# Layer 0 attention: the scores are made one unit ahead on TensorE

**Trace summary.** How to read it: one execution, slowest core, us unless ns; L and a number is a source line. 1 busy time by engine, 2 the same in 40 slices (tenths; PEclk the granted TensorE clock), 3 DMA queues, 4 the chain that set the end, 5 groups by cost and what they waited for, 6 DMA issues and landing times. The chain is left out here.

```text
span 3565.3 us, 70512 instructions
## 1 busy us (share of the span) xinstructions
PE 2737.2 (77%) x17730; PEld 1978.2 (55%) x17730; DVE 2380.0 (67%) x8156; ACT 1817.9 (51%) x4276; POOL 1096.7 (31%) x1397
## 2 busy tenths in 40 slices
PE   4888888643766739999999578849688888889585
PEld 2555555432355626666666467734465566557585
DVE  5888888845454448888888722343588888888523
ACT  3666666503321138777777334423577777763121
POOL 2222222102115431111110271631555445520535
PEclk9965555555678955555555599969555555559698
DMA  3112211095006722111111177826455555546365
GB/s 84 37 35 44 44 35 35 18 421 247 0 31 179 196 60 46 36 36 36 36 36 36 64 212 196 226 75 273 109 137 134 134 132 135 127 113 101 119 185 154
DMA packets 499678, 388.29 MB, mean 109 GB/s; under 512 B 168150, under 2 KB 452412, under 8 KB 497492
## 3 DMA queue, kind: packets, MB, share of 16 engines
q1 hardware_dynamic: 485076, 356.11, 36.4%
q0 software_dynamic: 14336, 29.39, 2.8%
HBM read 183.70 MB, written 201.65 MB: 108 GB/s over the span
## 5 line engine op out<-in xcount | busy, mean ns | idle before, releaser
L552 ACT ACTIVATE scratch<-scratch 128x256 f32<-128x256 f32 x1536 | 695.9, 500 | 511.4 <-POOL scratch L736 223.5
L424 PE MATMUL bank<-ident,scratch 128*128 128x128 f32 x3072 | 829.3, 423 | 101.3 <-DVE scratch L620 84.7
L424 PEld LDWEIGHTS bank<-ident,scratch 128*128 128x128 f32 x3072 | 536.8, 212 | 414.3 <-ACT scratch L552 207.2
L620 DVE SCALAR_TENSOR_TENSOR scratch<-bank,scratch 128x512 f16<-128x512 f32 x768 | 524.2, 683 | 36.9 <-ACT scratch L560 23.9
L413 PE MATMUL bank<-keep 48*128 48x256 bf16 x1536 | 452.0, 396 | 65.8 <-issue 52.4
L443 PEld LDWEIGHTS bank<-scratch 128*128 128x128 f16 x6144 | 332.3, 113 | 111.9 <-DVE scratch L626 57.4
L560 ACT ACTIVATE scratch<-bank 128x512 f16<-128x512 f32 x512 | 297.9, 582 | 83.1 <-PE bank L424 68.4
L443 PE MATMUL bank<-scratch 128*128 128x27 bf16 (+1 forms) x6144 | 309.2, 186 | 40.2 <-DVE scratch L626 36.4
L2131 POOL DMA_INDIRECT scratch<-answers,scratch x224 | 211.9, 946 | 264.6 <-DMA answers<-scratch 176.0
L336 POOL CAST scratch<-scratch 128x512 bf16<-128x512 f32 x192 | 102.4, 534 | 579.6 <-ACT scratch L885 486.6
L909 ACT ACTIVATE scratch<-w_iota,scratch 128x256 f32<-128x256 f32 x512 | 275.2, 589 | 1.6 <-DVE scratch L937 1.6
(11 more groups left out here) (270 smaller groups left out, 4273.2 us busy)
## 6 DMA issues: line engine op xcount, KB each, us to landing
numerators<-scratch SPq DMA_DIRECT2D x256, 168.0 KB, 3.0
keep<-operand_rows SPq DMA_DIRECT2D x192, 192.0 KB, 4.3
arena<-in_experts SPq DMA_DIRECT2D x142, 256.0 KB
arena<-in_experts SPq DMA_DIRECT2D x107, 322.0 KB
relative_keys<-scratch SPq DMA_DIRECT2D x32, 832.0 KB, 3.5
dispatched<-arena SPq DMA_DIRECT2D x5, 5120.0 KB, 39.0
answers<-arena SPq DMA_DIRECT2D x5, 5120.0 KB, 100.1
operand_rows<-scratch SPq DMA_DIRECT2D x96, 192.0 KB, 2.1
```

Of the source, the lines that this page charges most:

```text
L424: ins = pe.transpose(self.b_tr[u % 2][:, (e * QT + kt) * P:(e * QT + kt + 1) * P], self.p[:, u % P_RING, e, self.pad + kt * P:self.pad + ( ...
L552: ins = act.activation(self.p[:, u % P_RING, e, self.numbers], self.s[:, u % S_RING, e, :], ACT.Exp, bias=self.ext[:, u % S_RING, e:e + 1] ...
L620: dve.scalar_tensor_tensor(self.pT[:, slot, 1, :], self.b_tr[u % 2][:, :], NUMERATOR_SCALE, self.pT[:, slot, 0, :], ALU.mult, ALU.subtract ...
```

**Starting point.**

| what | value |
|---|---|
| time, median of 3 runs | 3547.79 us (3541.09 to 3552.64) |
| the profiled execution's own time | 3567.13 us |
| its span | 3565.3 us |
| PE (TensorE) busy in the span | 2737.2 us (77%) |
| DVE (VectorE) busy in the span | 2380.0 us (67%) |
| ACT (ScalarE) busy in the span | 1817.9 us (51%) |
| PE busy from 300 to 400 us, inside layer 0's attention | 89.02 of 100 us |
| DVE busy there | 86.61 of 100 us |
| granted TensorE clock there | 0.52 |

**Task.**

```python
q = x @ Wq
k = x @ Wk
v = x @ Wv
latent_kv = (k + v) @ W_down_kv
k_rec = latent_kv @ W_up_k
v_rec = latent_kv @ W_up_v
scores = einsum('bhqd,bhkd->bhqk', heads(q), heads(k_rec)) * scale
scores = clip(nan_to_num(scores), -CLAMP, CLAMP)
decay = exp(-LAMBDA_DECAY * TIME_STEP * abs(idx[:, None] - idx[None, :]))
scores = clip(nan_to_num(scores * decay), -CLAMP, CLAMP)
attn = softmax(scores, axis=-1)
out = einsum('bhqk,bhkd->bhqd', attn, heads(v_rec))
x = x + (out @ Wo)          # after the layer norm of x
```

**Patch.** In the attention of layer 0 TensorE makes the scores of the first unit before the first sequence's steps, and in step s those of unit s+1; in the last step of a sequence these are the first scores of the next sequence, so the wait for that sequence's loaded rows moves there. The other two attentions pass no lead and keep their order. No operand, bank or count of instructions changes.

```diff
--- before.py
+++ after.py
@@ -242,12 +242,12 @@
     LAG_T, LAG_R, LAG_PV, LAG_DIVIDE, LAG_TURN, LAG_OUT = 3, 4, 5, 6, 7, 8
     RAW_AT, SPLIT_AT, ROWS_AT, LOAD_AT, PREPARE_AT = 1, 3, 7, 9, 9
 
-    def __init__(self, nc, m, name, weights_ready, raw, v_taken=2, pad=0):
+    def __init__(self, nc, m, name, weights_ready, raw, v_taken=2, pad=0, lead=0):
 
 
         self.nc, self.m, self.name, self.pad = nc, m, name, pad
         self.weights_ready = weights_ready
-        self.raw, self.v_taken = raw, v_taken
+        self.raw, self.v_taken, self.lead = raw, v_taken, lead
         self.proj_steps = raw
         m.fresh()
         half = lambda n: m.carve(n // 2).bitcast(BF16)
@@ -415,6 +415,10 @@
                                 start=True, stop=True)
             ins.then_inc(self.sc_full, 1)
 
+        def rows_ready(b):
+            for loaded in self.rows_loaded:
+                pe.wait_ge(loaded, 2 * 16 * (b + 1))
+
         def transposes(b, u):
             pe.wait_ge(self.p_ready, UNITS * b + u + 1 + S_RING)
 
@@ -467,11 +471,19 @@
         def one(b, j, first, last):
             next_banks = [] if last else banks(b + 1, 1 - j)
 
-            for loaded in self.rows_loaded:
-                pe.wait_ge(loaded, 2 * 16 * (b + 1))
+            if first:
+                rows_ready(b)
+                for u in range(self.lead):
+                    scores(b, j, u)
+            elif not self.lead:
+                rows_ready(b)
             for step in self.steps(last):
-                if step < UNITS:
-                    scores(b, j, step)
+                if step + self.lead < UNITS:
+                    scores(b, j, step + self.lead)
+                elif step < UNITS and not last:
+                    if step + self.lead == UNITS:
+                        rows_ready(b + 1)
+                    scores(b + 1, 1 - j, step + self.lead - UNITS)
                 for b_, _, u in self.unit(b, j, step - self.LAG_T, first):
                     transposes(b_, u)
                 for b_, j_, u in self.unit(b, j, step - self.LAG_PV, first):
@@ -716,7 +728,7 @@
 
 def layer0_attention(nc, m, w, weights_ready):
 
-    A = Attention(nc, m, "a0", weights_ready, 3, v_taken=3)
+    A = Attention(nc, m, "a0", weights_ready, 3, v_taken=3, lead=1)
     clipped = m.carve(2, SEQ)
     top = m.carve(S_RING, 2)
     latent = m.carve(2, SEQ)
```

**After the run.** The kernel now needs 0.71% less time.

| | before | after |
|---|---|---|
| time, median | 3547.7 us (9 runs, 3539.43 to 3559.75) | 3524.84 us (9 runs, 3511.7 to 3532.22) |
| ratio | | 0.9929, 95% interval 0.9912 to 0.9946 |
| span of the profiled execution | 3565.3 us | 3513.9 us |
| first VectorE instruction of the next stage | 689.46 us | 668.20 us |
| units clipped from 150 to 650 us | 206 | 214 |

By the ratio the kernel is 0.71% faster, 25 us (the two medians lie 22.9 us apart), and the stage with the change ends 21.3 us earlier. Every figure of a stage is from one traced execution of its kernel.

A forecast was written before the change was run, and what follows sets the result against it. VectorE and TensorE were taken to set the pace in turns in layer 0's attention. Of 0.20 us a unit of waits for scores, 51 us over 256 units, 0.12 us or 31 us was kept, giving 3517 us, range 3493 to 3541.

The forecast's parts named there:

- Scores come behind every extra job, so a late TensorE reaches the clip at once: Layer 0's attention: TensorE's extra work delays scores, so VectorE's clip waits; 41.2 us in 55 of 206 units looked at.
- The example given: One unit where TensorE's 1.22 us projection stood ahead of the scores, and VectorE idled 0.96 us before the clip.
- The clip can no longer be held by extras of the unit before: With a whole unit of slack per pair of scores, TensorE's extras in unit u cannot hold the clip of u+1.
- The new wait for the bank fits into the wait for the left-over: Bank is freed about one 0.68 us eviction before the left-over; a 0.60 us pair of scores fits into that wait.
- the feared side: Later turning makes VectorE's left-over wait 0.1 us more than it gains in all 256 units: about 3573 us; slower 0.06.
- Part of the wait returns as VectorE waiting for the turned numerators: Layer 0's attention: with both engines close in pace, part of the 0.20 us a unit returns, as turned numerators gain no slack.
- ceiling of 51: VectorE's waits for scores, 41.2 us over 206 units or 0.20 us each, taken over all 256 units: 51 us.
- 0.12 of 0.20 us a unit kept, 31 us: Of the 0.20 us a unit that VectorE waits for scores, 0.12 us was taken as saved: 31 us.

**Why the prediction was right, and where a term was off.**

The forecast was 3517 us, in 3493 to 3541, faster with 0.82. Measured: 3524.84 us against 3547.7, ratio 0.9929 (0.9912 to 0.9946), 25 us in the runs and 21.3 us in the stage, which here is layer 0's attention up to the first VectorE instruction of the next part of the program.

**The main cause.** TensorE works through its steps in order, and in steps 1, 2 and 3 of each sequence, and twice more for the output, it has projections beside its unit. With the scores behind that work, VectorE stood still for 53.9 us over the stage until scores came, 44.7 us of them behind the next sequence's projections. Another 9.2 us lay behind the turning and projection of the output. With the scores a unit ahead the whole wait is 7.9 us. That the projections are the cause was shown by leaving out the next sequence's for 14 of 16 sequences: the old order's stage became 35.8 us shorter, its wait for scores fell to 13.1 us, and the lead was then worth 8.8 us and not 21.3. So 12.5 of the 21.3 us hang on the next sequence's projections; of the 8.8 that are left most go with the output, whose waits for scores fell from 9.1 to 2.7 us. With the scores ahead of all these projections but still behind the turning and the values, the stage kept 13.8 of the 21.3 us, although TensorE's wait for the left-over was nearly that of before (32.0 against 33.8 us from 150 to 650 us). So about two thirds of the gain come from overtaking the extra work itself, and the rest from overtaking a turning and values that the extra work had made late. A gain from filling TensorE's wait for the left-over doesn't show anywhere: units without extra work take 2.11 us in both orders.

**"Scores come behind every extra job, so a late TensorE reaches the clip at once": right.** The example given, the 1.22 us projection of the values in step 3, wasn't the largest: 29.5 of the 53.9 us lay behind step 2, where two projections of 1.22 us stand together and a single clip waited 2.27 us. The Trainium skill, page "TensorE: Matmul & The Clock Gate", section "Step-by-step: what each phase is for", says that matmuls stay in program order and that only weight loads are pulled ahead. The trace agrees: after the change the scores that began at 331.40 us needed a bank that the clip of 327.60 us had freed by 328.29, and they began only when the two projections in front of them, begun at 329.10 and 330.25, were through.

**"The clip can no longer be held by extras of the unit before": nearly.** 5.2 us remained in step 4, 0.50 us in the sequence shown, where the two projections of step 2, with a wait of 0.20 us ahead of them, hold the next scores up by 2.5 us, and an ordinary unit takes 2.11. Another 2.7 us are seven gaps that stood in every kernel with the lead: six of 0.39 to 0.45 us, each at the first clip of a round of the loop that takes two sequences at a time, and one of 0.26 us in step 8. In the kernel with the scores behind the values the profile lists them as issue, not as a wait for scores, so the scores' place isn't shown to be their cause.

**"The new wait for the bank fits into the wait for the left-over": right.** From 150 to 650 us TensorE's matmuls had waited 33.8 us for the left-over and 0.0 us ahead of the scores. After the change 1.2 us of waits for the left-over remained, and the idle time ahead of the scores was 10.6 us, 4.4 of it waits for the clip. Clips of units without extras still follow each other by 2.11 us. So the feared side, a turning later by 0.1 us in each of 256 units and 3573 us in all, did not come.

**"Part of the wait returns as VectorE waiting for the turned numerators": right in kind, but over half of it came by a path that wasn't named.** The forecast took 31 us as kept of a ceiling of 51, so 20 us as given back. What came back is 19.5 us: 8.3 as the left-over waiting for the turned copy, and 11.2 as the reduction in step 5 waiting for the last values of the sequence before. With the values' projection moved from step 3 to step 5 the second wait went (only 0.5 us behind the last unit stayed, as before the change) and the stage became 8.1 us shorter. The mis-sized term is "0.12 of 0.20 us a unit kept, 31 us": it was 21.3 us in the stage, 0.083 us a unit. The sum as measured: VectorE's idle time ahead of the clip fell by 42.2 us (92.4 to 50.2), 19.5 came back, which leaves 22.7, and VectorE's busy time is 1.4 us longer. So the term was too large because the ceiling was: the forecast had left nothing of the wait for scores standing, 51 us against 42.2. That the share given back, 20 us, was met by 19.5 is luck, as it was set by judgement and not by following a late turning to the next instruction that needs it.

**What to carry to other kernels.**

Where an in-order engine feeds a partner and also has irregular extra work, add up the partner's waits by step of the pipeline, not over the stage: they show at once that the loss lies behind the extras, and how long each lasts against the slack of each hand-over. Issuing one product a unit ahead takes only that product out of the lateness; products that keep their place (here the turning and the values) are the next to be waited for, so follow the delay to all that the engine makes, and spread the extras over separate units.

**What the runs showed that was not expected.**

- Cutting the projections from 128 or 256 columns to 16 hardly shortened some of them, in the old order from 58 to 640 us: with 32 rows of weights of 128 columns, 413 to 380 ns for 128 columns against 16; the query projection 600 to 406 ns for 256 against 16 (one sequence of 15 in these means has the full size). Here small matmuls didn't take the extra work out of a step; leaving the matmuls out did.
- The granted clock said nothing on the pace of this stage. Before, from 60 to 160 us it was 1.00, which is 2.4 GHz, and the turning took 429 ns; from 260 to 360 us it was 0.52, near the 1.2 GHz level, and it took 419 ns, with 41 units clipped in both. The Trainium skill, page "TensorE: Matmul & The Clock Gate", section "What's actually happening", names the same two levels; a turning twice as long at the lower one isn't seen in these records. Nor did the stage follow the clock: from 37 to 640 us the kernel after had 0.71, and the one with the values' projection moved had 0.52 and ended the stage 8.1 us earlier.
